# Attention scores as products of two 12-bit float32r parts, two heads side by side in 64-row tiles, with shared two-bank PSUM slots

**Trace summary.** One profiled execution on the slowest core, in us unless ns is written; L12 is line 12 of the kernel. 1 busy time (PEld: TensorE's weight loads), 2 busy tenths in 40 slices (PEclk: granted clock), 3 DMA queues, 4 the chain that ended last, 5 costly groups with the idle time before them and its releaser, 6 DMA issues.

```text
span 743.5 us, 18085 instructions
## 1 busy us (share of the span) xinstructions
PE 685.6 (92%) x5204; PEld 310.9 (42%) x5204; DVE 549.0 (74%) x1248; ACT 437.6 (59%) x933; POOL 212.0 (29%) x610
## 2 busy tenths in 40 slices
PE   3666999999979999996999999989999889999998
PEld 2442334434333443432343343324333236676765
DVE  5958988787857878784788888768885228777774
ACT  2542077676757767674677777657667754445431
POOL 4542023233222323322232332313233432211110
PEclk9996599999989999999899999999999999999999
DMA  7696202030320213032011303110004101311001
GB/s 184 199 237 195 53 3 63 17 73 5 73 63 21 53 26 74 5 73 59 23 43 36 75 5 73 41 48 4 9 12 145 37 12 38 105 42 42 14 14 29
DMA packets 40971, 43.21 MB, mean 58 GB/s; under 512 B 6997, under 2 KB 28981, under 8 KB 40821
## 3 DMA queue, kind: packets, MB, share of 16 engines
q1 hardware_dynamic: 40869, 41.99, 22.3%
HBM read 27.07 MB, written 13.24 MB: 54 GB/s over the span
## 4 chain that ended last, share of the span: by engine, by line
PE 79%; DVE 7%; issue 5%; DMA 3%; POOL 2%; ACT 2%; SPq 2%; POOLq 0%; DVEq 0%; ACTq 0%
PE ps L785 21%; PE ps L761 20%; PE ps L798 18%; PE ps L917 4%; PE ps L905 4%; PE ps L907 4%; PE ps L765 4%; DVE max_high L1023 2%; DVE max_low L1023 1%; DMA k_parts<-qk_split 1%; PE ps L816 1%; POOL qk_split L515 1%; PE ps L899 1%; PE ps L832 1%; ACT probs_long L672 1%
## 5 line engine op out<-in xcount | busy, mean ns | idle before, releaser
L672 ACT ACTIVATE probs_long<-ps 128x512 f32<-128x512 f32 (+3 forms) x640 | 304.9, 528 | 170.3 <-PE ps L798 144.9
L1023 DVE TENSOR_REDUCE max_high<-ps 128x1 f32<-128x256 f32 (+3 forms) x512 | 236.9, 484 | 54.4 <-PE ps L765 49.9
L761 PE MATMUL ps<-k_ext,q_ext 96*128 96x512 bf16 (+3 forms) x768 | 258.8, 348 | 13.2 <-DVE qk_rest L987 6.9
L798 PE MATMUL ps<-q_ext,k_ext 99*128 99x512 bf16 (+3 forms) x768 | 240.2, 331 | 11.5 <-issue 9.2
L574 POOL TENSOR_SCALAR_AFFINE_SELECT probs_long<-probs_long 128x128 f32<-128x128 f32 x384 | 113.0, 294 | 359.0 <-ACT probs_long L672 354.9
L1023 DVE TENSOR_REDUCE max_low<-ps 128x1 f32<-128x512 f32 x256 | 175.4, 685 | 45.9 <-PE ps L761 45.7
L785 PE MATMUL ps<-probs_long,v_ext 128*32 128x256 f32 (+2 forms) x2048 | 167.6, 399 | 0.2 <-ACT o_sb L646 0.2
L761 PEld LDWEIGHTS ps<-k_ext,q_ext 96*128 96x128 bf16 x768 | 75.6, 99 | 158.8 <-DVE max_high L1023 80.7
L765 PE MATMUL ps<-causal,identb 128*128 128x128 bf16 x512 | 115.4, 229 | 0.0
L798 PEld LDWEIGHTS ps<-q_ext,k_ext 99*128 99x128 bf16 x768 | 71.6, 98 | 82.5 <-ACT probs_long L672 31.9
L785 PEld LDWEIGHTS ps<-probs_long,v_ext 128*32 128x32 f32 x2048 | 40.4, 108 | 73.9 <-issue 66.2
(11 more groups left out here) (96 smaller groups left out, 437.2 us busy)
## 6 DMA issues: line engine op xcount, KB each, us to landing
q_ext<-q_parts SPq DMA_DIRECT2D x48, 192.0 KB
k_ext<-k_parts SPq DMA_DIRECT2D x48, 192.0 KB
q_parts<-qk_split SPq DMA_DIRECT2D x8, 384.0 KB, 4.0
k_parts<-qk_split SPq DMA_DIRECT2D x8, 384.0 KB, 4.6
x_all<-L_attn_X SPq DMA_DIRECT2D x8, 256.0 KB, 4.3
o_dram<-o_sb SPq DMA_DIRECT2D x64, 32.0 KB
o_in<-o_dram SPq DMA_DIRECT2D x8, 256.0 KB, 3.1
linv_in<-linv_dram SPq DMA_DIRECT2D x8, 256.0 KB, 3.3
```

Source lines behind the costliest of these rows:

```text
L672: nc.scalar.activation(probs(k, h, lo, hi), exp_bank(number, hi - lo), ACT.Exp) \
L761: mm = nc.tensor.matmul(bank(to, n), q_ext[0:KPAD, slot, h * S + t * P:h * S + (t + 1) * P], k_ext[0:KPAD, slot, h * S + k0:h * S + k0 + n ...
L798: nc.tensor.matmul(exp_bank(number, hi - lo), k_ext[0:KFULL, g, h * S + k * P:h * S + (k + 1) * P], q_ext[0:KFULL, g, h * S + lo:h * S + h ...
L1023: return nc.vector.tensor_reduce(to[:, mslot, h, t:t + 1], bank(max_bank(number), max_cols(t, part)[1]), axis=AX.X, op=ALU.max)
```

**Timings so far.**

| what | value |
|---|---|
| time, median of 3 executions | 744.93 us (744.33 to 747.46) |
| span of the profiled execution | 743.5 us |
| TensorE busy | 685.6 us (92%) |
| VectorE busy | 549.0 us (74%) |
| ScalarE busy | 437.6 us (59%) |
| GpSimd busy | 212.0 us (29%) |
| chain that ended last, TensorE's share | 79% |
| mean granted TensorE clock | 0.961 |

**Reference program.**

```python
x = L0_attn_X                                   # (4, 1024, 128) float32
scores = jnp.einsum('bhqk,bhsk->bhqs', q, k) * scale
scores = jnp.where(causal, scores, -jnp.inf)
attn = jax.nn.softmax(scores, axis=-1)
attn_out = jnp.einsum('bhqs,bhsk->bhqk', attn, v)
x = x + jnp.einsum('hdv,bhsv->bsd', o_w, attn_out)
...
x = x + _L0_ffn_ref(_layernorm(x), router, experts and shared weights)
```

**Patch.** Each of q and k is split into two parts, both float32r (the 4-byte form of which a 12-bit part is exact), in place of three bfloat16 parts. The four products of parts are 32 rows, with one row for the fixed term and two for the maximum. Heads are taken in pairs: one head of a pair lies in partitions 0 to 63, the other in 64 to 127, and the two matmuls of a pair write two neighbouring PSUM banks. Three slots of two banks, shared by maxima and exponentials in one order, stand in place of two rings of three banks. A reduction, an activation and a causal select of GpSimd each cover two heads. The diagonal blocks of two query tiles and four heads share a slot and are masked by two 512-column matmuls; partial maxima are joined by one reduction. The value matmuls of a key tile are cut at column 512 and not at multiples of 256.

```diff
+F32R = mybir.dt.float32r
...
-PARTS = 3
+PARTS = 2
+PAIR = 2
+ROWS = P // PAIR
 KS = PARTS * PARTS * DK
-KPAD = 96
-KFULL = KPAD + PARTS
+KMAX = KS + 1
+KFULL = KMAX + PARTS
+COEF_PARTS = 3
 STORES = 2
-LOADS = 2 * PARTS
+LOADS = 2 * PARTS * PAIR
 O_STORES = HG + 1
-PIECE = 256
-MAX_COST, EXP_COST = 192, 128
-VALUE_LAG = 0.05
-VALUE_GAP = 0.03
+MAX_COST, EXP_COST = 144, 120
+VALUE_LAG = 0.09
+SLOTS = 3
...
-        q_parts = nc.dram_tensor("q_parts", [PARTS, DK, H, TOKENS], BF16, kind="Internal").ap()
-        k_parts = nc.dram_tensor("k_parts", [H, DK, PARTS, TOKENS], BF16, kind="Internal").ap()
-        m_rows = nc.dram_tensor("m_rows", [2, PARTS, HG * S], BF16, kind="Internal").ap()
+        q_parts = nc.dram_tensor("q_parts", [PARTS, DK, H, TOKENS], F32, kind="Internal").ap()
+        k_parts = nc.dram_tensor("k_parts", [H, DK, PARTS, TOKENS], F32, kind="Internal").ap()
+        m_rows = nc.dram_tensor("m_rows", [2, PARTS, HG * S], F32, kind="Internal").ap()
...
-        k_ext = sb("k_ext", [P, G, HG * S], BF16)
+        k_ext = sb("k_ext", [P, G, HG // PAIR, S], F32R)
         v_ext = sb("v_ext", [P, 2, ST, HG, HW])
         probs_long = sb("probs_long", [P, 2, HG, S])
         probs_short = [sb(f"probs_short{k}", [P, HG, S - k * P]) for k in range(SHORT, ST)]
-        max_low = sb("max_low", [P, 2, HG, ST])
-        max_high = sb("max_high", [P, 2, HG, ST])
-        neg_max = sb("neg_max", [HG * ST, 2, PARTS, P], BF16)
-        neg_rest = sb("neg_rest", [HG * ST, 2, P])
+        max_parts = sb("max_parts", [P, 2, 3, PAIR, HG * ST // PAIR])
+        max_all = sb("max_all", [P, 2, PAIR, HG * ST // PAIR])
+        neg_max = sb("neg_max", [HG * ST, 2, PARTS, P], F32R)
...
-        def exp_bank(number, cols):
-            return bank(2 + number % EXP_RING, cols)
-        def max_bank(number):
-            return 2 + EXP_RING + number % MAX_RING
+        def probs(k, heads, lo, hi):
+            return probs_long[:, k % 2, heads, lo:hi] if k < SHORT else probs_short[k - SHORT][:, heads, lo - k * P:hi - k * P]
+        def slot_banks(slot, cols):
+            return ps[:, (2 + PAIR * slot) * BANK:(2 + PAIR * (slot + 1)) * BANK] \
+                .rearrange("p (r n) -> p r n", r=PAIR)[:, :, 0:cols]
...
+        def spans(k):
+            return [(k * P, BANK), (BANK, S)] if k < LOWER else [(k * P, S)]
+        EXP_UNITS = [(k, i, s) for k in range(ST) for i in range(len(spans(k))) for s in range(HG // PAIR)]
+        PIECES = [(k, i) for k in range(ST) for i in range(len(spans(k)))]
+        EXPS = len(EXP_UNITS)
+        def exp_number(k, i, s):
+            return EXP_UNITS.index((k, i, s))
+        def off_units(t):
+            return [("off", t, s, part, lo, min(lo + BANK, t * P)) for part, lo in enumerate(range(0, t * P, BANK), 1)
+                    for s in range(HG // PAIR)]
+        def diag_units(t):
+            return [("diag", t)]
+        LATE_UNITS = diag_units(4) + diag_units(6) + off_units(7) + off_units(6) + off_units(5) + off_units(4)
+        EARLY_UNITS = off_units(2) + off_units(1) + off_units(3) + diag_units(0) + diag_units(2)
+        MAX_UNITS = LATE_UNITS + EARLY_UNITS
+        LATE = len(LATE_UNITS)
+        TURN = LATE + 2
         UNITS = len(MAX_UNITS)
-        LEAD_N = len(LEAD)
...
+        LEAD_UNITS = EARLY_UNITS + MAX_UNITS
+        LEAD_N = len(LEAD_UNITS)
+        LEAD_TURN = LEAD_N - UNITS + TURN
+        def max_cols(u):
+            return CH if u[0] == "diag" else u[5] - u[4]
+        def timed(items):
+            whole, at, found = sum(c for c, _ in items), 0, []
+            for cost, what in items:
+                found.append((at / whole, what))
+                at += cost
+            return found
+        EXP_TIMES = timed([(PAIR * (spans(k)[i][1] - spans(k)[i][0]) + EXP_COST, ("exp", e))
+                           for e, (k, i, _) in enumerate(EXP_UNITS)])
+        MAX_TIMES = timed([(PAIR * max_cols(u) + MAX_COST, ("max", m)) for m, u in enumerate(MAX_UNITS)])
+        EXP_ENDS = [at for at, _ in EXP_TIMES[1:]] + [1.0]
+        VALUE_TIMES = [((at := EXP_ENDS[exp_number(k, i, HG // PAIR - 1)] + VALUE_LAG) % 1, ("value", (k, i), at >= 1))
+                       for k, i in PIECES]
+        FRONT_TIMES = [(1 / 8, ("front", 0)), (5 / 8, ("front", 1)), (7 / 8, ("front", 2))]
+        def in_time(*lists):
+            return [what for _, what in sorted(sum(lists, []), key=lambda o: o[0])]
+        FULL_JOBS = [(*what, at % SLOTS) for at, what in enumerate(in_time(EXP_TIMES, MAX_TIMES))]
+        SHORT_JOBS = [j for j in FULL_JOBS if j[0] == "exp" or j[1] < LATE or j[1] == TURN]
+        LAST_JOBS = [("exp", e, e % 2) for e in range(EXPS)]
+        assert len(FULL_JOBS) == UNITS + EXPS and len(FULL_JOBS) % SLOTS == 0
+        TAKEN = LEAD_N + NG * UNITS - (UNITS - LATE - 1) - UNITS
+        def slot_before(jobs, jobs_before, at):
+            slot = jobs[at][2]
+            inside = [j for j in jobs[:at] if j[2] == slot]
+            return (*inside[-1][:2], 0) if inside else (*[j for j in jobs_before if j[2] == slot][-1][:2], 1)
...
-                q_to, k_to = (ext[0:KS, g, :].rearrange("r (h n) -> r h n", h=HG) for ext in (q_ext, k_ext))
...
+                for r in range(PAIR):
+                    heads, tokens, base = slice(g * HG + r, (g + 1) * HG, PAIR), bass.ds(b * S, S), r * ROWS
+                    for p in range(PARTS):
+                        sp.dma_start(q_ext[base + p:base + KS:PARTS, g, :, :].bitcast(F32),
+                                     q_parts[:, :, heads, tokens].rearrange("a i h n -> (a i) h n")) \
+                            .then_inc(qk_loaded[g], 16)
...
-                sp.dma_start(q_ext[KPAD:KFULL, g, :], m_rows[g % 2, :, :]).then_inc(max_loaded[g], 16)
+                for r in range(PAIR):
+                    base, half = r * ROWS, HG * S // PAIR
+                    sp.dma_start(q_ext[base + KMAX:base + KFULL, g, :, :].bitcast(F32).rearrange("p s n -> p (s n)"),
+                                 m_rows[g % 2, :, r * half:(r + 1) * half]).then_inc(max_loaded[g], 16)
...
-            def split_low(c, par):
-                for w in range(2):
-                    pool.wait_ge(mid_ready, 2 * c + w + 1)
-                    nc.gpsimd.tensor_tensor(qk_split[:, par, w, 2, :], qk_rest[:, par, w, :], qk_split[:, par, w, 1, :],
-                                            ALU.subtract).then_inc(split_ready, 1)
...
-                        for h in range(HG):
-                            wait_alone(pool, exp_done, EXP_RING + n * EXPS + exp_number(k, h) + 1)
-                            diag = probs(k, h, k * P, (k + 1) * P)
+                        for s in range(HG // PAIR):
+                            wait_alone(pool, exp_done, EXPS + n * EXPS + exp_number(k, 0, s) + 1)
+                            diag = probs(k, slice(PAIR * s, PAIR * (s + 1)), k * P, (k + 1) * P)
                             nc.gpsimd.affine_select(out=diag, in_=diag, compare_op=ALU.is_ge, fill=0.0, base=0,
-                                                    pattern=[[1, P]], channel_multiplier=-1).then_inc(masked, 1)
...
-                for w in range(2):
-                    a.wait_ge(rest_ready, 4 + 2 * c + w + 1)
-                    nc.scalar.activation(qk_split[:, par, w, 1, :], qk_rest[:, par, w, :], ACT.Copy) \
-                        .then_inc(mid_ready, 1)
...
-                        for h in range(HG):
-                            for i, (lo, hi) in enumerate(exp_spans(k)):
-                                number = exp_number(k, h, i)
+                        for i, (lo, hi) in enumerate(spans(k)):
+                            for s in range(HG // PAIR):
+                                number = exp_number(k, i, s)
+                                slot = [j[2] for j in (LAST_JOBS if last and g == G - 1 else FULL_JOBS)
+                                        if j[:2] == ("exp", number)][0]
                                 a.wait_ge(scores_ready, n * EXPS + number + 1)
-                                nc.scalar.activation(probs(k, h, lo, hi), exp_bank(number, hi - lo), ACT.Exp) \
-                                    .then_inc(exp_done, 1)
+                                nc.scalar.activation(probs(k, slice(PAIR * s, PAIR * (s + 1)), lo, hi),
+                                                     slot_banks(slot, hi - lo), ACT.Exp).then_inc(exp_done, 1)
                         if k == 0 and g > 0:
...
-            def max_unit(u, number, at, slot, turn_slot, turned, scores=True):
...
+            def score_pair(slot, col, contraction, left, right, g, s, start=True):
+                for r in range(PAIR):
+                    rows = slice(r * ROWS, r * ROWS + contraction)
+                    to = (2 + PAIR * slot + r) * BANK + col
+                    (left_of, left_at), (right_of, lo, hi) = left, right
+                    mm = nc.tensor.matmul(ps[:, to:to + hi - lo], left_of[rows, g, s, left_at * P:(left_at + 1) * P],
```

(165 more changed lines are left out.)

138 lines of the change are left out of this document (32 added, 106 removed).

**Effect.** The edit cost 26.4% of the run time.

The changed kernel takes 945.53 us (938.97 to 959.37) where the kernel before takes 746.19 us: 1.264 times as long, with a 95% interval of 1.258 to 1.270.

What follows compares the result with a forecast made beforehand. TensorE was taken to set the attention's pace: 4.7 us less a group, 75 us in sixteen groups, plus about 8 us before, so 745 - 83 is about 662 us; predicted 660 us, range 622 to 712 us.

Steps and rivals of the forecast that it cites:

- priced every column at 0.45 ns: Attention, TensorE: a column of a one-pass product costs 0.45 ns, from (396 - 222) / 384 in the earlier profile.
- named way to a slower end: Float32r products take several passes or pairs do not overlap: two passes without overlap, about 1,010 us; slower 0.10.
- One pass and overlap: Attention score products: if float32r takes one pass and two 64-row tiles run side by side, 18,432 score columns are left.
- TensorE's own time: Attention, per head group: TensorE's busy time falls from 30.8 us to about 22.5 us.
- Stalls of the shared slots: Attention: three shared slots and value matmuls in the in-order queue add 5 us of stalls, making a group 27.5 us.
- savings of VectorE and ScalarE: Attention, per group: halved reductions save VectorE 3.7 of 24.7 us; 24 fewer activations save ScalarE 4 of 21.6 us.
- 8.4 us of streaming: Attention, TensorE per group: score and mask columns fall from 18.6 us to 10.2 us, 8.4 us less.
- Stage 1 and lead-in: Before the attention: lead-in maxima and the stage 1 split lose two passes on ScalarE and GpSimd, about 8 us more saved.

**Why the prediction was wrong.**

**The cause of the outcome: the clock of TensorE, by the rows that the products use.** The forecast priced every column at 0.45 ns, the price at 2.4 GHz in the trace of before, and took the clock for given. The change cut the score products from 96 and 99 rows of the array to 33 and 35 in each 64-row half. The clock then stayed at 0.50 (1.2 GHz) in almost all of the attention, a head group took 46.4 us and not 32.2 us, and these groups hold 213 of the 214 us between the two profiled executions. Three runs show that the rows do it. The old kernel, with nothing edited but the rows of its products, to 33 and 35, went from 745 us to 1,202 us with a clock of 0.573. The new kernel, with its rows padded to 62 and 64 by zeros and ones, went from 945.5 us to 776.8 us with a clock of 0.914. The old kernel with 64 rows, whose products change the tile of the array as often as with 33 and 35 (95 and 96 times in a group, where it was 38), took 1,012 us at 0.73, so those changes alone don't explain the clock. This step was missing in the forecast altogether; its named way to a slower end was several passes or no overlap, and neither happened, but for the shortest pairs, which overlap and still gain nothing.

**How it shows.** The profile says that TensorE is busy 90% of the span, so busy time doesn't warn. The Trainium skill, "TensorE: Matmul & The Clock Gate", section "What's actually happening", says that the default state is throttled and that how busy the engine has been lifts it. The granted clock did fall at standstills of 4 to 5 us, in the old kernel at 218 us and in a version of the new one (with short reductions and exponentials) at 201 us, as by that rule. But the old kernel with 33 and 35 rows was busy 200.0 of 200 us (100 to 300 us) at a clock of 0.50, and the padded new kernel 63.7 of 75 us (254 to 329 us) at 1.00: in this case the busy share alone did not decide, and the measurement stands. With 96 and 99 rows the clock had fallen at that pause at 218 us and was back at 225 us; with 33 and 35 rows and the same waits it never came back in the attention; in the new kernel it stayed down for hundreds of microseconds, though it also had a stretch of 30 us at the full clock, and one of about 100 us in the version with short reductions and exponentials.

**The other suspects.** Without overlap in the pairs, and so with as many columns as before the change, the new kernel took 1,186 us at a clock of 0.583: fewer columns are not the main cause. (It also had the rows of only one head in use at a time; the old kernel with its rows cut and its columns untouched is the cleaner evidence.) With short reductions and exponentials, so that TensorE waited little for slots, it took 816 us at 0.729: waits may add to it, but eight of the groups still ran at half. The padded version has the pairs and the slot waits, and its clock was back. What exactly the chip counts (rows in use, or rows that switch) is open; zeros on one side and ones on the other were enough.

**One pass and overlap: right.** In the new kernel at the full clock the timeline shows (start, duration; PEld is a weight load):

```profile
548.69 0.34 PE L748 MATMUL ps<-q_ext,k_ext 35*128 35x384 f32 x2
548.87 0.34 PE L748 MATMUL ps<-k_ext,q_ext 33*128 33x384 f32 x2
...
550.01 0.59 PEld L748 LDWEIGHTS ps<-k_ext,q_ext 33*128 33x128 f32 x8
550.19 0.56 PE L748 MATMUL ps<-k_ext,q_ext 33*128 33x128 f32 x8
550.67 0.11 PEld L769 LDWEIGHTS ps<-causal,identb 128*128 128x128 bf16 x2
550.68 0.60 PE L769 MATMUL ps<-causal,identb 128*128 128x512 bf16 x2
```

Two products of 384 columns take 0.18 us from start to start, where 384 columns at 0.45 ns are 0.17 us: one pass, side by side. The Trainium skill, "TensorE: Matmul & The Clock Gate", section "The mechanism" of Part 3, says that tiles in different row groups run concurrently; the trace agrees for these.

**TensorE's own time: 22.5 us forecast, 26.8 us measured.** The forecast took what a group of the old kernel keeps TensorE busy, 30.8 us, less half of the streaming of the score products. The 26.8 us are a group of the new kernel at the full clock with short reductions and exponentials, so that TensorE waits little for slots. The gain of the pairs was taken for all columns alike, and two kinds of pairs don't give it:

- Pairs of 128 columns, 24 in a group. The eight products in the lines above start in pairs 0.06, 0.11 and 0.11 us apart, and the later pairs of weight loads start 0.11 us apart too, where overlapping pairs would be at 0.45 x 128 = 0.058 us a pair. So a short pair takes as long as its two products one after the other. The loads seem to set this pace; no run tests it. By these figures it is about 24 x 0.05 = 1.2 us a group.
- The first pair after a change of tile. In the run of the 26.8 us two pairs of 512 columns follow the value products (start, duration):

```profile
145.36 0.86 PE L796 MATMUL ps<-probs_short,v_ext 128*32 128x256 f32 x16
146.15 0.50 PE L759 MATMUL ps<-k_ext,q_ext 33*128 33x512 f32 x2
146.49 0.40 PE L759 MATMUL ps<-q_ext,k_ext 35*128 35x512 f32 x2
146.72 0.39 PE L759 MATMUL ps<-k_ext,q_ext 33*128 33x512 f32 x2
```

The first pair takes 0.34 us to the next start, the second 0.23 us. That happens about 14 times in a group: 1.5 us. In the old kernel the first product after such a change took only 0.01 us more.

A change of tile itself costs 0.1 us as well, but these were in the 30.8 us already: the traces have 38 of them in a group of the old kernel, most of them around the value products, and 29 in one of the new, which gives 0.9 us back. Of the 4.3 us that leaves an estimated 2.5 us, most likely slot waits that even this run still has; that share was not measured.

**Stalls of the shared slots: 5 us forecast, at least 4.9 us measured.** That is 31.7 us of an undisturbed group of the padded kernel less the 26.8 us. As those 26.8 us seem to hold some 2.5 us of waits themselves, the close match is partly luck. The savings of VectorE and ScalarE came too (1,224 ns for two heads against twice 685 ns), but off the path.

**So even with the clock back there is no gain.** 26.8 + 4.9 = 31.7 us a group, against 30.95 us of an undisturbed group before. The 8.4 us of streaming that the change saves go to short pairs, to pairs that follow a change of tile, and most of all to waits for slots. With pauses and their dips of the clock, and 12 us of later start (its first maxima are stored at 99.3 us, not at 87.0 us), the padded kernel ends at 1.04 times the time of before.

**Stage 1 and lead-in: 8 us forecast, 1.5 us measured.** The first group's maxima are stored at 85.5 us instead of 87.0 us. The passes taken from ScalarE and GpSimd were not on the path. By the trace the stage was rather held by transfers, which the four-byte parts made larger (512 KB a store, and 384 KB before): a stretch of the new kernel shows the DMA share, the column behind the clock, at 1.01. But the clock is at 0.66 there, where the old kernel has 0.85, and no run tells the two causes apart:

```profile
40.00:60.00 20.00, 7.32 (x30) 4.42 (x28) 5.10 (x9) 5.38 (x11) 0.40 (x1) 0.66 1.01 292
```

**What to carry to other kernels.**

Before a change makes TensorE's products shorter in rows or packs them, ask whether the clock will hold: read the granted clock next to the busy share, and look at how fast it comes back after a standstill. If it doesn't come back, try padding the contraction with zeros against ones to the full tile: here a pair of 384 columns took 0.18 us with and without it, the longer load of the padding cost 14 us once, and the whole returned 169 of the 199 us that this change had cost. Price a pack by its shortest products and by what follows each change of tile, not by columns alone, and charge transfers when a format gets wider.

**What the runs showed of the hardware.**

- The same instructions at 96 and 99, 64, and 33 and 35 contraction rows were granted a mean clock of 0.961, 0.73 and 0.573 (745, 1,012 and 1,202 us). From the first to the second the changes of tile in a group also rise, from 38 to 95; from the second to the third they stay.
- The clock holds its level: at 33 and 35 rows and with few waits, the new kernel ran at 1.00 for about 100 us until a pause of 4.5 us, and then for some 350 us at 0.50.
- A change between a 64-row tile and the full array costs about 0.1 us each way: the weight load behind it is not hidden. Float32r products of 128 columns, each with its own weight load, take 0.11 us a pair, no less than one after the other.
- Float32r products of 33 to 64 rows stream in one pass, 384 columns in 0.18 us, two at a time.
